# Input, store and norms drawn into neighbouring stages, and attention scores taken one tile ahead in the last steps

**Profiler page.** One profiled execution on the slowest core, in us unless ns is written; L12 is line 12 of the kernel. 1 busy time (PEld: TensorE's weight loads), 2 busy tenths in 40 slices (PEclk: granted clock), 3 DMA queues, 4 the chain that ended last, 5 costly groups with the idle time before them and its releaser, 6 DMA issues. The chain is left out here.

```text
span 1973.7 us, 43557 instructions
## 1 busy us (share of the span) xinstructions
PE 1727.6 (88%) x15560; PEld 1114.3 (56%) x15560; DVE 1378.6 (70%) x2393; ACT 1319.0 (67%) x4478; POOL 1094.5 (55%) x986
## 2 busy tenths in 40 slices
PE   4898699997999999797299999689998899999887
PEld 2565477774456777453144444367775466777545
DVE  4454599983579999255288888499985378998446
ACT  3343588885438888544199999478886437888641
POOL 0453699993279999302222220489995168999500
PEclk9798799999999999999599999899999899999999
DMA  2000111100201111100556553211100302110011
GB/s 59 2 2 29 34 33 29 24 19 23 71 11 44 28 23 23 33 17 0 85 95 107 94 100 44 56 34 23 30 22 12 82 2 50 23 34 18 12 43 43
DMA packets 68878, 74.81 MB, mean 38 GB/s; under 512 B 18532, under 2 KB 52536, under 8 KB 66616
## 3 DMA queue, kind: packets, MB, share of 16 engines
q1 hardware_dynamic: 68664, 72.03, 17.8%
HBM read 27.99 MB, written 10.49 MB: 19 GB/s over the span
## 5 line engine op out<-in xcount | busy, mean ns | idle before, releaser
L434 POOL TENSOR_TENSOR rsum<-pa,pb 128x512 f32<-128x512 f32 x256 | 324.4, 1288 | 67.6 <-DVE pa L352 56.2
L632 ACT ACTIVATE ffn_prob<-sc,ffn_nmax 128x128 f32<-128x128 f32 x1024 | 360.3, 386 | 1.4 <-DVE ffn_nmax L580 1.4
L679 POOL TENSOR_TENSOR ffn_prob<-ffn_prob,ffn_rden 128x512 f32<-128x512 f32 x256 | 265.0, 1056 | 99.1 <-DVE ffn_rden L590 99.0
L443 POOL TENSOR_TENSOR rsum<-rsum,ffn_rnt 128x512 f32<-128x512 f32 x256 | 262.1, 1045 | 7.7 <-ACT ffn_rnt L654 5.1
L632 ACT ACTIVATION_READ_ACCUMULATOR ffn_prob<-sc,ffn_nmax 128x1 f32 x1024 | 231.9, 226 | 0.0
L362 DVE TENSOR_TENSOR pb<-proj,ffn_tab 128x512 f32<-128x512 f32 x236 | 161.9, 686 | 82.4 <-ACT rn L404 81.5
L580 DVE TENSOR_REDUCE ffn_nmax<-sc 128x4 f32<-128x512 f32 x256 | 163.9, 682 | 20.1 <-PE sc L510 20.0
L342 PE MATMUL pt<-ident,rsum 128*128 128x128 f32 x960 | 155.2, 286 | 15.2 <-POOL rsum L443 12.4
L520 PE MATMUL pt<-ident,ffn_prob 128*128 128x128 f32 x1024 | 141.1, 278 | 18.6 <-POOL ffn_prob L679 17.2
L342 PEld LDWEIGHTS pt<-ident,rsum 128*128 128x128 f32 x960 | 102.4, 142 | 95.9 <-ACT ffn_ptb L640 70.5
L371 DVE TENSOR_REDUCE ffn_ss<-rn 128x16 f32<-128x1024 f32 x128 | 154.8, 1209 | 0.0
(11 more groups left out here) (234 smaller groups left out, 4289.0 us busy)
## 6 DMA issues: line engine op xcount, KB each, us to landing
ffn_v<-ffn_v SPq DMA_DIRECT2D x128, 128.0 KB, 2.3
column_ks<-qk_parts SPq DMA_DIRECT2D x64, 128.0 KB
rn<-Y SPq DMA_DIRECT2D x32, 128.0 KB, 2.4
qk_parts<-column_hi SPq DMA_DIRECT2D x64, 64.0 KB, 2.0
qk_parts<-column_lo SPq DMA_DIRECT2D x64, 64.0 KB, 1.9
column_qs<-qk_parts SPq DMA_DIRECT2D x32, 128.0 KB
column_qs<-qk_parts SPq DMA_DIRECT2D x64, 64.0 KB
rn<-Y SPq DMA_DIRECT2D x32, 127.5 KB, 2.4
```

The lines of the kernel that those rows point to most:

```text
L434: pool.tensor_tensor(K.sm[:, r, w], K.m1[:, r, w], K.m2[:, r, w], ALU.add).then_inc(S.f_sum, 1)
L443: pool.tensor_tensor(heads(K.sm[:, r, w]), heads(K.sm[:, r, w]), K.rnt[:, r, w * HEADS:(w + 1) * HEADS].unsqueeze(2).broadcast_to([P, HEAD ...
L632: ins = act.activation(K.prob[:, r, e, k], K.sc[e][:, tokens(k)], ACT.Exp, bias=K.nmax[:, e, k:k + 1], accum_out=K.den[:, r, e, k:k + 1])
L679: pool.tensor_tensor(K.prob[:, r, e], K.prob[:, r, e], K.rden[:, r, e].unsqueeze(2).broadcast_to([P, 4, P]), ALU.mult).then_inc(S.f_pn, 1)
```

**Old kernel.**

| what | us |
|---|---|
| median of 3 runs | 1975.42 |
| profiled execution | 1975.52 |
| its span | 1973.7 |
| mean granted TensorE clock | 0.954 |
| TensorE busy (share of the span) | 1727.6 (88%) |
| VectorE, ScalarE, GpSimd busy | 1378.6, 1319.0, 1094.5 |
| norm of the linear attention | 21 to 42 |
| its weight loads | 42.2 to 54.1 |
| first matmul of the linear attention | 54.1 |
| exponentials with their sums, ScalarE, 128 tiles | 592.2 |
| linear attention ends | 191.2 |
| first feed-forward stage ends, column norm begins | 911.6 |
| first matmul of the column attention may begin | 950.6 |
| column attention ends, norm of the second feed-forward stage begins | 1240.6 |
| its first query product | 1264.6 |
| its second attention block ends | 1878.6 |
| last residual of the last feed-forward block ends | 1958.1 |

**Reference program.**

```python
def _layer(x, wqkv, qs, ksc, wo, lg, lb, w1, b1, w2, b2):
    h = shift_token(x)                    # second half of the channels comes from the token before
    q, k, v = jnp.split(h @ wqkv, 3, axis=-1)
    q, k, v = (to_heads(q), to_heads(k), to_heads(v))   # 8 heads of 64
    q = l2norm(q) * qs
    k = l2norm(k) * ksc
    q, k = rotary_xpos(q, k)
    o = local_attention(q, k, v)          # windows of 64, each with the window before it
    x = x + o.transpose(0, 2, 1, 3).reshape(b, n, INNER) @ wo
    h = shift_token(x)
    h = (h - h.mean(-1)) / jnp.sqrt(h.var(-1) + 1e-05) * lg + lb
    a, g = jnp.split(h @ w1 + b1, 2, axis=-1)
    return x + (a * jax.nn.gelu(g, approximate=False)) @ w2 + b2
...
x = x + _L0_attn_a_ref(_layernorm(x, axis=-1), ...)
x = x + _L0_ffn_ref(_layernorm(x, axis=-1), ...)       # two layers
x = x + _L0_attn_b_ref(_layernorm(x, axis=-1), ...)
x = x + _L0_ffn_ref(_layernorm(x, axis=-1), ...)
```

**Change tried.** Load, first norm and the loads of the linear attention's weights become one block with the input in eight transfers, in which GpSimd takes the low parts. The column attention's weights are loaded, cleared and split in its norm's block. The norm ahead of each two-layer stage runs inside the first attention block: five pairs ahead of the fill, three in its steps, in four centre banks. Shifted rows for a feed-forward block are transferred from within the attention block ahead of it. In the last steps (from tile 27) the scores alternate between two sets of banks and run one tile ahead; at every fourth step the scores come after the values. GpSimd adds X and Y in the last feed-forward block of a stage, whose residual then goes to X. The output is transposed, copied by ScalarE and stored within the last feed-forward block.

```diff
--- before.py
+++ after.py
@@ -76,82 +76,132 @@
 
 
 
-def load_block(nc, K):
+def front_block(nc, K, A):
...
         @block.sync
         def _(sp):
...
+            sp.dma_start(K.ident[:], d["c_ident"]).then_inc(S.ident_in, 16)
+            for j in range(2):
+                sp.dma_start(K.tok[:, 4 * j:4 * j + 4, :], x[:, 4 * j:4 * j + 4, :]).then_inc(S.x_in[j], 16)
+            sp.dma_start(K.cent_w[:], d["c_cent"]).then_inc(S.cent_in, 16)
+            sp.dma_start(K.mean_w[:], d["c_mean"]).then_inc(S.mean_in, 16)
+            for j in range(2, PAIRS):
+                sp.dma_start(K.tok[:, 4 * j:4 * j + 4, :], x[:, 4 * j:4 * j + 4, :]).then_inc(S.x_in[j], 16)
...
+                sp.dma_start(masks[64 * r:64 * r + 64, 2 * P:4 * P], d["c_mask"][64 - 64 * r:128 - 64 * r]).then_inc(S.mask_in, 16)
...
         def _(pe):
...
+            def turn(j):
+                pe.wait_ge(S.x_in[j], 16)
                 if j >= 2:
...
+            for p in range(PAIRS):
+                if p + 3 < PAIRS:
+                    turn(p + 3)
+                variance(p)
+                if p + 2 < PAIRS:
+                    centre(p + 2)
...
         def _(dve):
...
+            def normal(p):
+                dve.wait_ge(S.ln_rstd, p + 1)
+                if p >= 2:
...
+                dve.tensor_copy(K.HI[:, pair(p)], K.lnf[:, p % 2]).then_inc(S.ln_hi, 1)
+            for j in range(3):
...
+                normal(p)
+            dve.wait_ge(S.mask_in, 16 * 3)
+            dve.tensor_copy(K.mask[:], masks.rearrange("p (x k) -> p x k", x=2))
             dve.tensor_copy(K.identb[:], K.ident[:])
-            for j in range(PAIRS):
-                dve.wait_ge(K.s.xt_done, j + 1)
-                dve.tensor_copy(K.X[:, j * PAIR:(j + 1) * PAIR], K.proj[j % 2][:]).then_inc(K.s.xt_out, 1)
...
-def norm_block(nc, K, n, add_y=False, split=False, layer=None):
+            split_linear_weights(dve, K, A)
+def norm_block(nc, K, n, split=False, column=None):
 
     S = K.s
...
     with nc.Block() as block:
-        if layer is not None:
-            @block.sync
-            def _(sp):
-                load_attention_weights(sp, K, layer)
+        @block.sync
+        def _(sp):
+            load_column_weights(sp, K, column)
 
         @block.gpsimd
         def _(pool):
-            if add_y:
-                for p in range(PAIRS):
-                    pool.tensor_tensor(K.X[:, pair(p)], K.X[:, pair(p)], K.Y[:, pair(p)], ALU.add).then_inc(S.ln_add, 1)
-            if layer is not None:
-                pool.memset(K.hs, 0.0)
-                split_attention_weights(pool, K, layer)
+            clear_column_tiles(pool, K, column)
 
...
 def load_attention_weights(sp, K, n):
 
     S, d, l = K.s, K.d, n % DEPTH
-    sp.dma_start(K.stage[:, 0:3 * INNER], d["L0_ffn_wqkv"][l]).then_inc(S.wa_in, 16)
...
+        sp.dma_start(K.stage[:, part(k)], d["L0_ffn_wqkv"][l, :, part(k)]).then_inc(S.wa_w[k], 16)
     sp.dma_start(K.rot, d["c_rot"]).then_inc(S.wa_in, 16)
...
...
     pt = K.pt
     begin = 0 if n % DEPTH else FIRST
+    score_banks = lambda i: K.proj if i >= LATE and (i - LATE) % 2 == 0 else K.sc
...
+    pair = lambda p: slice(p * PAIR, (p + 1) * PAIR)
+    ahead = 4
+    cent = (pt[0], pt[1], K.sc[0], K.sc[1])
+    var = lambda p: K.ob if p <= ahead and p % 2 else K.ss
+    due = lambda i: i - FIRST + ahead if begin < 0 and i < 0 and i - FIRST + ahead < PAIRS else None
 
...
-                load_shifted(sp, K, n, 0)
-                load_shifted(sp, K, n, 1)
+                load_attention_weights(sp, K, n)
+                sp.wait_ge(S.f_z, n // DEPTH + 1)
+                for q in range(2):
+                    sp.wait_ge(S.ln_nrm, entry + q + 1)
+                    load_shifted(sp, K, n, q)
             load_mlp_weights(sp, K, n)
             for q in range(PAIRS):
                 if q + 2 < PAIRS:
+                    if begin < 0:
+                        sp.wait_ge(S.ln_nrm, entry + q + 3)
                     load_shifted(sp, K, n, q + 2)
                 middle_values(q)
+            for k, (p0, p1) in enumerate(SHIFTS):
+                c0, c1 = p0 * PAIR, p1 * PAIR
+                sp.wait_ge(S.f_sc, 2 * TILES * n + (2 * (TILES - 4) if p1 <= PAIRS // 2 else 2 * TILES))
+                sp.wait_ge(S.f_y, PAIRS * n + p1)
+                sp.dma_start(K.shifted[0:64, c0:c1], K.Y[0:64, c0:c1]).then_inc(S.g_h[k], 16)
+                sp.dma_start(K.shifted[64:128, c0:c1].rearrange("p (s t) -> p s t", t=SEQ)[:, :, 1:SEQ],
+                             K.Y[64:128, c0:c1].rearrange("p (s t) -> p s t", t=SEQ)[:, :, 0:SEQ - 1]).then_inc(S.g_h[k], 16)
 
         @block.tensor
...
@@ -554,13 +657,28 @@
                     pe.wait_ge(S.f_y, PAIRS * n + p)
                 pe.matmul(K.ss[:], K.wo[:, c], K.ot[:, c], start=(c == 0), stop=(c == CHUNKS - 1)).then_inc(S.f_wo, 1)
 
+            if begin < 0:
+                centre(0)
+                centre(1)
+                for p in range(ahead + 1):
+                    centre(p + 2)
+                    variance(p)
+                pe.wait_ge(S.wa_lo, 3 * n + 2)
             for i in range(begin, LAST):
                 if 0 <= i + LEAD < TILES:
                     query_key(pe, K, n, i + LEAD, K.proj)
-                if 0 <= i < TILES:
+                if due(i) is not None and i > FIRST:
+                    if due(i) + 2 < PAIRS:
+                        centre(due(i) + 2)
+                    variance(due(i))
+                if 0 <= i <= LATE and i % 4:
                     scores(i)
+                if LATE < i < TILES - 1:
+                    scores(i + 1)
                 if 0 <= i + 3 < TILES:
                     values(i + 3, i)
+                if 0 <= i <= LATE and i % 4 == 0:
+                    scores(i)
                 if 1 <= i <= TILES:
                     turn_probabilities(i - 1)
                 if 2 <= i:
@@ -571,13 +689,15 @@
                     attend(i - 1)
                 if 0 <= i + LEAD - 1 < TILES:
                     turn_tile(i, i + LEAD - 1, 0)
+                if i == LATE:
+                    scores(i + 1)
 
         @block.vector
...
+            if begin < 0:
+                for p in range(ahead + 1):
+                    normal(p)
+                    if p in (1, 3):
+                        high_parts(dve, K, n, p // 2)
+                dve.wait_ge(S.wa_tab, n + 1)
             for i in range(begin, LAST):
                 j = i + LEAD
                 if 0 <= j < TILES:
                     times_sin(dve, K, n, j, 0, K.proj)
-                if 0 <= i < TILES:
+                if 0 <= i <= LATE:
                     maxima(i)
                 if 1 <= i <= TILES:
                     keep_probabilities(i - 1)
+                if LATE < i < TILES - 1:
+                    maxima(i + 1)
                 if 0 <= j < TILES:
                     times_cos(dve, K, n, j, 0, K.proj).then_inc(S.f_m, 1)
                     times_cos(dve, K, n, j, 1, K.proj)
                     times_sin(dve, K, n, j, 1, K.proj).then_inc(S.f_m, 1)
                     norms(dve, K, n, j)
+                if i == LATE:
...
-                if i in (FIRST, FIRST + 2):
-                    high_parts(dve, K, n, (i - FIRST) // 2)
+                if due(i) is not None and i > FIRST:
+                    normal(due(i))
                 if i % 4 == 0 and 0 <= i and i // 4 + 2 < PAIRS:
                     high_parts(dve, K, n, i // 4 + 2)
...
+                        ins = act.activation(K.prob[:, r, e, k], score_banks(i)[e][:, tokens(k)], ACT.Exp,
+                                             bias=K.nmax[:, r, e, k:k + 1], accum_out=K.den[:, r, e, k:k + 1])
                     ins.then_inc(S.f_ex, 1)
 
...
+                    if due(i) + 1 < PAIRS:
+                        square(due(i) + 1)
+                    inverse_root(due(i))
                 if 0 <= i + 3 < TILES:
                     keep_values(act, K, n, i + 3, K.ob)
-                if 1 <= i <= TILES:
+                if 1 <= i <= LATE:
                     keep_probabilities(i - 1)
                 if 0 <= i < TILES:
                     exponentials(i)
-                if 1 <= i <= TILES:
+                if LATE + 1 < i <= TILES + 1:
+                    keep_output(i - 2)
+                if LATE < i <= TILES:
+                    keep_probabilities(i - 1)
+                if 1 <= i <= LATE:
                     keep_output(i - 1)
                 if 0 <= j - 1 < TILES:
...
+            if begin < 0:
+                pool.memset(K.hs, 0.0).then_inc(S.f_z, 1)
+                pool.wait_ge(S.f_z, n // DEPTH + 1)
+                split_query_key_weights(pool, K, n)
+                low_parts(pool, K, n, 0)
+                scale_tables(pool, K, n)
+                split_value_weights(pool, K, n)
+                low_parts(pool, K, n, 1)
             for i in range(begin, LAST):
                 j = i + LEAD
...
@@ -707,28 +876,37 @@
     cent = (K.pt[0], K.pt[1], K.sc[0], K.sc[1])
     var = (K.ss, K.ob)
 ```

(152 more changed lines are left out.)

260 lines of the change are left out of this document (146 added, 114 removed).

**Estimate beforehand.** The prediction took waits at the seams between stages as what the change removes, steady stretches staying unchanged: 27 + 17 + 18 + 11 + 14 + 4 = 91 us, from 1975.4 to about 1885 us, range 1868 to 1906.

**Outcome.** Faster: a run takes 5.3% less time than it did.

The kernel after takes 1870.45 us (median of 4 runs, 1867.61 to 1874.46) against 1975.77 us for the kernel before in the same comparison: 105.3 us less, a ratio of 0.9471 (95% interval 0.9448 to 0.9494). The profiled execution took 1867.61 us, its span is 1865.8 us, the mean granted TensorE clock 0.974 (0.954 before).

What follows compares the result with a forecast made beforehand.

Steps and rivals of the forecast that it cites:

- A higher clock all over the program: Whole program, rival in a follow-up: gain from higher granted clock; separating front and column seam returns more than 60 us.
- Front: Start to first linear attention matmul, 54.1 us: joined input, norm and weight loads overlap, ending near 27; 27 us removed.
- Column seam: Norm and weights before column attention, 39 us: X plus Y leaves the path, weights load under the norm; 17 removed.
- Feed-forward norms: Norms ahead of two-layer stages: first query product waits for five pairs, three more in the fill; 9 us twice, 18.
- Feed-forward starts: Centre matmuls waited 16.0 us in four for shifted rows; loading them in the attention removes 11 us.
- Attention tails: Last attention steps: 6.5 us a tile, scores waiting for exponentials; two sets of banks give about 5.8, 14 in four blocks.
- Store: Program end: 15.6 us behind the last residual become 5, transposes add 7 us on a busy TensorE; 4 us removed.
- The strongest way to the other side: All 128 attention tiles: scores behind values at every fourth step, and norm in the fill, stretch each 0.8 us; time 1987.

**Why the prediction was right in sign and range, and 15 us short.**

**The main cause.** The change gained 105.3 us (1975.8 to 1870.5) by taking waits out of the seams between stages and out of the last steps of the attention blocks; the long stretches did not change. With each part put back alone, the front and the column seam cost 40.0 us, the two norms ahead of the feed-forward stages 20.6, the attention tails 27.6, the early transfers and the store together 18.3: in sum 106.5 us, the whole gain, so the parts are nearly independent. The runs of one kernel spread over 2 to 8 us, so each part is known to some 2 us only and the close agreement is partly chance. From the first to the 27th tile an attention block took 193.5 to 194.5 us before and 193.9 after, and the column attention 290.0 and 290.2.

**A higher clock all over the program** was the rival. The mean granted clock did rise from 0.954 to 0.974, but with the front and column seams separated again the kernel lost 40.0 us, the length of the two seams, and the linear attention behind the front took 138.2 us, inside the 135.8 to 138.4 that the same code took behind a joined front. The clock is seen to matter near the waits only. In the last step of the last attention TensorE was granted 0.81 before and 1.00 after, and the 24 value matmuls in it took 1.73 and 1.12 us; at the start of the last feed-forward 0.84 and 1.00. Those two stretches in the kernel before (window, length, busy time of TensorE, its weight loads, VectorE, ScalarE and GpSimd, granted clock, DMA share, GB/s):

```profile
1869.30:1878.40 9.10, 5.97 (x36) 3.26 (x36) 1.57 (x3) 1.62 (x3) 2.04 (x2) 0.81 0.00 0
1878.60:1900.00 21.40, 16.02 (x30) 5.63 (x30) 6.45 (x10) 13.06 (x22) 0.12 (x1) 0.84 0.45 98
```

"TensorE: Matmul & The Clock Gate" in the Trainium skill says, under "What's actually happening", that the throttled state of 1.2 GHz is the default and activity releases it. These rows agree, and by that rule a removed wait gives back more than its own length.

**Front: forecast 27 us, gained 23.1.** The forecast counted VectorE's copies, products and casts and put their end near 27 us; the first product of the linear attention started at 31.0. The step that failed is the engine: the first five products of the norm follow one another by 2.15 us, while VectorE's three operations make 1.81. They wait for the inverse root, behind a chain of ScalarE (0.58, 0.69 and 0.63 us, plus 0.32 of waiting for the variance matmul). Four gaps of 2.15 us make 1.4 of the 4.0 us. Another 1.5 is the cast of the mask and the cast of the identity, which VectorE makes between the norm's last cast (ended at 28.3 us) and the weight split (begun at 29.8), and which the forecast's list does not name. The rest is not traced. A merged loop runs at the pace of its slowest ring, not at that of the engine with the new work.

**Column seam: forecast 17, gained 16.9.** The step, that the weights load under the norm and the sum of X and Y leaves the path, was right: 39.1 us became 22.2.

**Feed-forward norms: forecast 18, measured 20.6** with the norms put back. The forecast let the first query product wait for five pairs of the norm, near 13 us, and then took off something for three more pairs in the fill. The product came 14.4 us after the block's start (24.0 before), 9.6 us earlier, and each norm gained 10.3 us in all, so no cost of the three in the fill shows.

**Feed-forward starts: forecast 11, net 9 to 11.** The forecast took 11 of the 16 us for which the first matmuls of the four feed-forward blocks had waited for shifted rows. With the rows transferred ahead of it, such a block gained 3.6 to 4.0 us, more than the 2.6 us of wait that went at its first matmul. The transfers of later rows are waited for no more either, and the clock in the first 21.4 us is 0.92, and 1.00 in the last block, where it was 0.84 in three blocks and 0.92 in one; how much each gives is not told apart. But the last pair of transfers, 1.1 us to issue, comes behind the last residual of the attention, whose block now ends 1.75 us after it instead of 0.2. The forecast missed both, and they nearly cancel.

**Attention tails: forecast 14, measured 27.6; the largest miss.** Two steps were wrong. First the size: the forecast took 4.6 us a tile for the exponentials from busy sums (592 us in 128 tiles). An exponential of 0.39 us and the read of its sum of 0.23 overlap in the trace: eight pairs begin 0.34 us apart and take 2.75 us from the first to the copy behind them. So 5.8 us was no floor of a step: between the 27th and the 32nd tile the five steps are 6.5, 7.7, 6.9, 4.2 and 2.7 us (in one block the third is 5.3). Their mean is 5.5 us against 6.6 with the tails put back, 22.4 us in four blocks, so the 5.8 itself came out near by luck. The other 4.7 us are in the last step of each block (7.9 us for 9.1), which the forecast put at nothing. The Trainium skill's "Perfetto Trace Analysis", section "Identifying the Most-Contended Engine", warns of TensorE's matmul busy share because its instructions are pipelined, and takes ScalarE's for a fair measure. Here adding up ScalarE's records, which overlap, misled too, by 4.6 against 2.75 us.

Second the mechanism: the forecast said that steps of 6.5 us were set by scores that wait for the exponentials, and that a second set of banks frees them. ScalarE held the ring: its copy of the turned probabilities began at 1865.89 us and the exponentials followed at 1866.37, whereas the second maxima were done at 1865.46. This is the kernel before:

```profile
1862.63 0.63 ACT L646 COPY ffn_ot<-ob 128x512 f32<-128x512 f32 x1
1865.89 0.58 ACT L640 COPY ffn_ptb<-pt 128x512 f32<-128x512 f32 x1 [2.62 <-PE pt L520]
1866.37 0.37 ACT L632 ACTIVATE ffn_prob<-sc,ffn_nmax 128x128 f32<-128x128 f32 x1
```

And this is the kernel after, where the exponentials come before both copies and the copy waits 0.16 us:

```profile
1769.33 0.62 ACT L782 COPY ffn_ot<-ob 128x512 f32<-128x512 f32 x1
1770.11 0.58 ACT L776 COPY ffn_ptb<-pt 128x512 f32<-128x512 f32 x1 [0.16 <-PE pt L621]
1770.77 0.37 ACT L768 ACTIVATE ffn_prob<-proj,ffn_nmax 128x128 f32<-128x128 f32 x1
```

Neither half works alone. With both the kernel takes 1870.5 us, with neither 1898.1, with the second banks and the scores ahead but ScalarE's old order 1902.3, and with the new order but one set of banks and no scores ahead 1931.9. There are two rings. One runs over ScalarE's copy; the new order opens it. The new order then lays the next scores behind TensorE's value product; only scores issued one tile ahead, into banks that are free, open that one.

**Store: forecast 4, gained about 9.** Both halves of the mechanism were right: the time behind the last residual fell from 15.6 us to 4.0 (the residual ends at 1861.8), and the transposes land on a full TensorE. Their price was mis-sized. The forecast had 7 us for seven groups of four; in the last feed-forward a pair of sequences takes 7.20 us where it took 6.76, so 0.44 a group, and the eight residuals spread over 2.8 us more. These are the residuals of two pairs and one group of four after the change:

```profile
1848.04 0.75 DVE L1101 SCALAR_TENSOR_TENSOR X<-ob,colp,X 128x512 f32<-128x512 f32 x1
...
1852.34 0.60 PE L999 MATMUL pt<-ident,X 128*128 128x128 f32 x4
...
1855.24 0.75 DVE L1101 SCALAR_TENSOR_TENSOR X<-ob,colp,X 128x512 f32<-128x512 f32 x1
```

The prediction does not say where its 7 us come from; in the front of the kernel before, where the same transposes wait for copies, eight groups took 7.14 us.

**The range.** The time lies 2.5 us above its lower end. It held because the terms that came out too high, the front by 4 us and the starts by up to 2, met those that came out too low, the tails by 14, the store by 5 and the norms by 3; that part is luck.

**The strongest way to the other side** in the prediction was a slower step in all 128 tiles from the scores behind the values at every fourth one. Four tiles take 30.0 us for 29.7, and with that order put back the kernel took 1868.8 us, not to be told from 1870.5. That this reordering gives anything is not shown.

The 1.1 us that the two traces show gained in the linear attention, whose code didn't change, is within what that code shows from kernel to kernel (135.8 to 138.4 us). What stays open: how the 18.3 us of transfers and store split, and the 40.0 us of front and column seam, is read from the stages of traces and not timed apart.

**What to carry to other kernels.**

Price a seam by the stage that replaces it, on the ring that will set its pace, and add what TensorE gets back when it no longer restarts at the lower clock. In a tail whose engines all show idle time, follow each engine's own order of instructions around the loop: an instruction that waits for the tile before, placed ahead of work that is ready, closes a ring that more buffers can't open, and a new order without the buffers can close a worse one. Take the length of repeated small instructions from their starts, not from their summed busy time.

**What the runs showed of the hardware that was not expected.**

- ScalarE: in the tail of the kernel before an exponential on 128x128 took 0.37 to 0.41 us and the read of its accumulator 0.20 to 0.25, but pairs start 0.34 us apart.
- Four float32 transposes of 128x128 cost a full TensorE 0.44 us, and its next matmul began 0.36 us after the first of them (1852.34 to 1852.70) at a granted clock of 1.00.
- A last attention step of 9.1 us became 7.9 us with the granted clock at 0.81 and 1.00; its 24 value matmuls took 1.73 and 1.12 us.
